# Skipping empty slots, splitting weight casts and moving conversions in a two-stage mixture-of-experts kernel

**Profile.** How to read it: one execution, slowest core, us unless ns; L and a number is a source line. 1 busy time by engine, 2 the same in 40 slices (tenths; PEclk the granted TensorE clock), 3 DMA queues, 4 the chain that set the end, 5 groups by cost and what they waited for, 6 DMA issues and landing times. The chain is left out here.

```text
span 2047.0 us, 30063 instructions; the slowest of 8 cores (1991.3 to 2047.0 us)
## 1 busy us (share of the span) xinstructions
PE 1679.9 (82%) x10299; PEld 836.1 (41%) x10299; DVE 646.9 (32%) x1282; ACT 751.1 (37%) x1564; POOL 509.9 (25%) x454
## 2 busy tenths in 40 slices
PE   1778979997998863688999998879897897879787
PEld 0434434443444422345545553533343343434343
DVE  4282112121221124445554343474221121211121
ACT  2512322232223212266776665512233242423232
POOL 1002111111111112245543343000034333252322
PEclk9898989998999885799999997889899999989899
DMA  9997999999999989379997889982769779598753
GB/s 247 222 124 142 200 197 239 184 205 190 239 178 204 193 191 207 114 124 148 144 148 99 102 100 191 172 88 105 245 157 193 207 163 222 147 174 242 114 106 59
DMA packets 123983, 344.28 MB, mean 168 GB/s; under 512 B 15813, under 2 KB 16069, under 8 KB 119976
## 3 DMA queue, kind: packets, MB, share of 16 engines
q0 software_dynamic: 98832, 221.88, 68.1%
q1 hardware_dynamic: 22792, 111.55, 16.3%
q10 hardware_dynamic: 2192, 8.65, 1.4%
HBM read 402.90 MB, written 138.15 MB: 264 GB/s over the span
## 5 line engine op out<-in xcount | busy, mean ns | idle before, releaser
L574 PE MATMUL bk<-m,m 128*128 128x512 bf16 (+1 forms) x2112 | 442.6, 370 | 32.4 <-ACT m L726 17.2
L591 PE MATMUL bk<-m,m 128*128 128x512 bf16 x1888 | 453.7, 395 | 18.5 <-DVE m L1069 9.1
L574 PEld LDWEIGHTS bk<-m,m 128*128 128x128 bf16 x2112 | 199.2, 99 | 264.7 <-issue 50.4
L591 PEld LDWEIGHTS bk<-m,m 128*128 128x128 bf16 x1888 | 185.6, 101 | 240.4 <-issue 62.3
L726 ACT ACTIVATE m<-bk,m 128x512 bf16<-128x512 f32 (+1 forms) x264 | 172.0, 658 | 254.6 <-PE bk L574 246.4
L1072 DVE TENSOR_SCALAR m<-bk,m 128x512 f32<-128x512 f32 x150 | 109.5, 749 | 468.1 <-PE bk L591 441.2
L1172 POOL DMA_INDIRECT m<-zd,m x105 | 103.6, 986 | 516.9 <-issue 195.4
L798 ACT COPY m<-bk 128x1024 bf16<-128x1024 bf16 x135 | 136.1, 1010 | 184.0 <-PE bk L700 182.9
L1540 PE MATMUL bk<-m,m 128*128 128x256 bf16 (+1 forms) x1088 | 136.7, 283 | 31.5 <-ACT m L1676 16.3
L1181 POOL DMA_INDIRECT out<-m,m x75 | 119.4, 1592 | 166.9 <-DVE m L1072 72.3
L1812 POOL TENSOR_TENSOR m<-m,m 128x768 bf16<-128x768 bf16 x64 | 105.6, 1650 | 197.5 <-DVE m L1789 197.5
(11 more groups left out here) (167 smaller groups left out, 1577.2 us busy)
## 6 DMA issues: line engine op xcount, KB each, us to landing
m<-eW POOLq DMA_DIRECT2D x38, 2048.0 KB, 25.5
m<-wb SPq DMA_DIRECT2D x28, 2048.0 KB, 16.2
wb<-eW POOLq DMA_DIRECT2D x72, 512.0 KB, 11.2
Yd<-m SPq DMA_DIRECT2D x60, 512.0 KB, 8.5
m<-x ACTq DMA_DIRECT2D x4, 2048.0 KB, 22.7
zd<-m SPq DMA_DIRECT2D x32, 256.0 KB, 17.7
wb<-eW POOLq DMA_DIRECT2D x4, 2048.0 KB, 68.5
out<-m SPq DMA_DIRECT2D x16, 512.0 KB
```

Source lines behind the costliest of these rows:

```text
L574: mm = pe.matmul(bank[2 + n % 2][:, 0:w], wt[:, c, dh * P:(dh + 1) * P], XT[:, c, 0:w] if subs[i][2] == 4 else XT5[:, c, :], start=(c == 0 ...
L591: mm = pe.matmul(ybank[q % 3], H[:, c, b * P:b * P + P], wt[:, c, 512 * n:512 * n + 512], start=(c == 0), stop=(c == DC - 1))
```

**Old kernel.**

| what | value |
|---|---|
| time, median of 3 runs | 2028.42 us (2016.46 to 2029.82) |
| profiled execution, time | 2048.5 us |
| profiled execution, span of the slowest core | 2047.0 us |
| spans of the 8 cores | 1991.3 to 2047.0 us |
| granted TensorE clock, by core | 0.927 to 0.936 |
| TensorE busy | 1679.9 us (82%) |
| VectorE, ScalarE, GpSimd busy | 646.9, 751.1, 509.9 us |
| DMA issued by GpSimd: expert weights cast on the way to their slot | 38 of 2048 KB, 25.5 us to landing |
| DMA issued by GpSimd: conversions into `wb` | 72 of 512 KB, 4 of 2048 KB |
| DMA issued by GpSimd: row gathers, scatters | 135, 75 |

**Computes.**

```python
x = x + 0.5 * ffn(layernorm(x))       # first stage
x = x + attention(layernorm(x))       # 16 heads, window of 32 on either side
x = x + 0.5 * ffn(layernorm(x))       # last stage

def ffn(xt):                          # D = H = 1024, E = 15, K = 3
    shared = relu(xt @ sW1 + sb1) @ sW2 + sb2
    probs = softmax(xt @ router_W + router_b)
    top_p, top_i = top_k(probs, 3)
    cw = zeros((n, 15)).at[arange(n)[:, None], top_i].set(top_p)
    h = relu(einsum('nd,edh->neh', xt, eW1) + eb1)
    ye = einsum('neh,ehd->ned', h, eW2) + eb2
    return shared + einsum('ned,ne->nd', ye, cw)
```

**Patch.** An empty slot now gets a row number past the end of `zd`, and the gather skips rows out of bounds, in place of fetching row 0; the row of zeros and the second list of row numbers go. The gathers no longer branch on the expert's count. A weight cast is issued as four DMAs of a quarter each; in the first stage those of an expert's first matrix alternate with gathers, in the last those of both matrices with gathers and scatters. In the last stage, experts 4, 8 and 10 are converted into `wb` after the gathers of the first two experts have been issued; before, expert 10 alone was converted, at the stage's start, and 4 and 8 were cast on their way to the slot. The first `m2` product of an expert or a shared group waits for each of the eight relu results ahead of the matmul that reads it, in place of for the last of them ahead of all.

```diff
@@ -38,7 +38,7 @@
 ZW = D // 2 + NE
 MID = {4: "s2", 9: "s3"}
 
-CONV_1, CONV_A, CONV_3, DIRECT = (12,), (0, 1, 2, 3, 5, 6, 7, 9, 13), (10,), (4, 8, 11, 14)
+CONV_1, CONV_A, CONV_3, DIRECT = (12,), (0, 1, 2, 3, 5, 6, 7, 9, 13), (4, 8, 10), (11, 14)
 
 C_ID, C_UP, C_IO, C_ON = 0, 128, 256, 384
 F_IO, F_VAL, F_INV, F_PIX, F_EPS = 0, 15, 32, 49, 50
@@ -115,8 +115,8 @@
     eb2 = nc.dram_tensor("eb2", [NE, D], F32, kind="ExternalInput").ap()
     out = nc.dram_tensor("out", [TOWN, D], F32, kind="ExternalOutput").ap()
 
-    zd1 = nc.dram_tensor("zd1", [TX + 1, D], BF16).ap()
-    zd3 = nc.dram_tensor("zd3", [TOWN + 1, ZW], F32).ap()
+    zd1 = nc.dram_tensor("zd1", [TX, D], BF16).ap()
+    zd3 = nc.dram_tensor("zd3", [TOWN, ZW], F32).ap()
     wb = nc.dram_tensor("wb", [NE + 1, 2, P, DC * D], BF16).ap()
     Yd1 = nc.dram_tensor("Yd1", [NB1 * P, D], F32).ap()
 
@@ -339,14 +337,18 @@
             sy.dma_start(wb[NE, m - 1], wslot(("p1", "s", m)).rearrange("p c n -> p (c n)")
                          ).then_inc(*swst[m - 1].up("end", 16))
 
-        def issue_w(g, tag, src):
+        def issue_w(g, tag, src, parts=(0, 1, 2, 3)):
             u = units[tag]
-            if before[u] in (units[("p1", "s", 1)], units[("p1", "s", 2)]):
-                g.wait_ge(*swst[before[u] - units[("p1", "s", 1)]].at("end"))
-            if before[u] in last_user:
-                s, key = last_user[before[u]]
-                g.wait_ge(*s.at(key))
-            g.dma_start(wslot(tag), src.rearrange("(c p) n -> p c n", p=P)).then_inc(*wl[slot[u]].up(u, 16))
+            if parts[0] == 0:
+                if before[u] in (units[("p1", "s", 1)], units[("p1", "s", 2)]):
+                    g.wait_ge(*swst[before[u] - units[("p1", "s", 1)]].at("end"))
+                if before[u] in last_user:
+                    s, key = last_user[before[u]]
+                    g.wait_ge(*s.at(key))
+            for k in parts:
+                g.dma_start(wslot(tag)[:, 2 * k:2 * k + 2, :],
+                            src.rearrange("(c p) n -> p c n", p=P)[:, 2 * k:2 * k + 2, :]
+                            ).then_inc(*wl[slot[u]].up(u, 16))
 
 
         def ffn(ps, nch, early, cap, zd, Yd, nblk, subs, load_x, first_w, converted, next_w, split):
@@ -580,7 +582,6 @@
 
                 wt = wslot((ps, subs[i][0], 2))
                 if 0 in blocks:
-                    pe.wait_ge(*hr.at((ps, hseq[("m1", i, 7)])))
                     pe_need_w(pe, (ps, subs[i][0], 2))
                 for b in blocks:
                     for n in range(2):
@@ -659,12 +662,13 @@
                         q = yseq[it]
                         w = cn[groups[g][b]]
                         if b == 0 and n == 0:
-                            pe.wait_ge(*hr.at((ps, hseq[("s1", g, 7)])))
                             pe_need_w(pe, sh_unit(g, 2))
                         if q >= 3:
                             pe.wait_ge(*yev.at((ps, q - 3)))
                         wt = wslot(sh_unit(g, 2))
                         for c in range(DC):
+                            if b == 0 and n == 0:
+                                pe.wait_ge(*hr.at((ps, hseq[("s1", g, c)])))
                             mm = pe.matmul(ybank[q % 3][0:w, :], H[:, c, b * P:b * P + w],
                                            wt[:, c, 512 * n:512 * n + 512], start=(c == 0), stop=(c == DC - 1))
                         mm.then_inc(*m2d.up((ps, "s", g, b, n)))
@@ -828,7 +830,8 @@
                     v.nop().then_inc(*cs.up("split"))
                 if not load_x:
                     v.memset(XW5[:, D // 2:], 0.0)
-                    v.memset(xw[3][:, D // 2:], 0.0)
+                    for t in xw:
+                        v.memset(t[:, D // 2:], 0.0)
                     v.drain()
                 for it in seq:
                     k = it[0]
@@ -1000,7 +1003,7 @@
                                         in1=Sqf[:, :, j].unsqueeze(2).broadcast_to((P, TOPK, P)),
                                         op=ALU.is_equal)
                         v.drain()
-                        v.tensor_scalar_mul(B[:, :, 1, :], B[:, :, 0, :], float(j))
+                        v.tensor_scalar_mul(B[:, :, 1, :], B[:, :, 0, :], float(16 - j))
                         v.drain()
                         v.tensor_scalar_mul(B[:, :, 0, :], B[:, :, 0, :], pix)
                         v.drain()
@@ -1008,21 +1011,12 @@
                     elif k == "idx":
                         v.wait_ge(*abd.at((ps, nch - 1)))
                         v.tensor_scalar(out=tmp.rearrange("p a b -> p (a b)")[:, 0:NBX], in0=invb[:, NBX:2 * NBX],
-                                        scalar1=128.0, scalar2=None, op0=ALU.mult)
+                                        scalar1=-128.0, scalar2=float(TX), op0=ALU.mult, op1=ALU.add)
                         v.drain()
                         v.tensor_tensor(out=idx, in0=tmp.rearrange("p a b -> p (a b)")[:, 0:NBX],
-                                        in1=invb[:, 0:NBX], op=ALU.add)
+                                        in1=invb[:, 0:NBX], op=ALU.subtract)
                         v.drain()
                         v.nop().then_inc(*idr.up(ps))
-                        if not load_x:
-                            far = tmp.rearrange("p a b -> p (a b)")[:, 0:NBX]
-                            v.tensor_scalar(out=far, in0=idx, scalar1=0.0, scalar2=FAR,
-                                            op0=ALU.is_equal, op1=ALU.mult)
-                            v.drain()
-                            v.scalar_tensor_tensor(out=oidx, in0=far, scalar=-1.0, in1=idx,
-                                                   op0=ALU.add, op1=ALU.add)
-                            v.drain()
-                            v.nop().then_inc(*odr.up(ps))
                     elif k == "cw":
                         for q in range(TOPK):
                             dst = cw[:, 0:nch, 0:NE] if q == 0 else tmp[:, 0:nch, :]
@@ -1101,14 +1092,14 @@
                                          ).then_inc(*ld2.up("end", 16))
                 for j in range(nch):
                     sy.wait_ge(*zr.at((ps, j)))
-                    sy.dma_start(zd[P * j + 1:P * j + 1 + cn[j], 0:zw],
+                    sy.dma_start(zd[P * j:P * j + cn[j], 0:zw],
                                  zb[j % nz][0:cn[j], :].bitcast(zdt)).then_inc(*zst[j % nz].up((ps, j), 16))
                     if load_x and j in (9, 13):
                         keep_shared(sy, 1 + (j > 9))
                 if not load_x:
                     load_wb(sy, (ps, 0, 2))
                     sy.wait_ge(*wzr.at(ps))
-                    sy.dma_start(zd[1:TOWN + 1, zw:zw + NE].rearrange("(j p) d -> p j d", p=P),
+                    sy.dma_start(zd[0:TOWN, zw:zw + NE].rearrange("(j p) d -> p j d", p=P),
                                  lg[:, 0:nch, :]).then_inc(*wzs.up(ps, 16))
                     late = [j for j in ofin if j // 4 == ng - 1]
                     for j in ofin:
@@ -1142,7 +1133,7 @@
                     sy.wait_ge(*yst[yb % nys].at((ps, yb)))
 
             def pool_prog(g):
-                cnt = g.alloc_register(f"rows_of_expert_pool_{ps}")
+                last_row = g.snap(g.to_reg((TX if load_x else TOWN) - 1))
 
                 def gather(i, blocks):
                     r, b0, nb = subs[i]
@@ -1153,33 +1144,22 @@
                             g.wait_ge(*tdn.at((ps, tseq[("t", j)])))
                         if not load_x:
                             g.wait_ge(*wzs.at(ps))
-                    if split and blocks[-1] in (0, 3):
-                        g.reg_load(cnt, nint[0:1, r:r + 1])
                     for b in blocks:
                         h = home(i, b)
                         ago = [q for q in range(i) if subs[q][2] == nb]
                         if ago:
                             sg = tev if split else tdn
                             g.wait_ge(*sg.at((ps, tseq[("gt", ago[-1], b)])))
-                        if split and (nb == 1 or b == 3):
-                            with g.If_lt(cnt, (4 * P if nb == 1 else 3 * P) + 1):
-                                g.indirect_dma_start(xrow[h][0:16, :], None, zd, bass.IndirectOffsetOnAxis(
-                                    ap=idx[0:16, b0 + b:b0 + b + 1], axis=0)).then_inc(*gx[h].up((ps, i), 16))
-                            with g.Else():
-                                g.indirect_dma_start(xrow[h], None, zd, bass.IndirectOffsetOnAxis(
-                                    ap=idx[:, b0 + b:b0 + b + 1], axis=0)).then_inc(*gx[h].again(16))
-                        else:
-                            g.indirect_dma_start(xrow[h], None, zd, bass.IndirectOffsetOnAxis(
-                                ap=idx[:, b0 + b:b0 + b + 1], axis=0)).then_inc(*gx[h].up((ps, i), 16))
-
-                last_row = None if load_x else g.snap(g.to_reg(TOWN - 1))
+                        g.indirect_dma_start(xrow[h], None, zd, bass.IndirectOffsetOnAxis(
```

(49 more changed lines are left out.)

**Estimate beforehand.** The prediction took TensorE to bound the kernel, lacking mostly gathered rows. Its terms, 15 + 35 + 7 + 5 - 7 = 55 us, took 2028 to 1973 us, with a range of 1930 to 2016 us.

**After the run.** Run time went up by 1.7%.

The kernel became slower: ratio 1.0173 to the kernel before, 95% interval 1.0125 to 1.022. Four runs took 2054.10, 2054.75, 2073.05 and 2084.22 us, and five of the kernel before 2016.46 to 2030.98 us.

What follows compares the result with a forecast made beforehand.

Steps and rivals of the forecast that it cites:

- the charge of 5 us for the moved conversions: Last stage: six casts, about 79 us from 1396 us, run ahead of the third expert's gather, wanted near 1515: 5 us lost.
- the strongest way to the other side: Last stage: casts stretch to 25 us, third gather lands at 1550, TensorE idles 35 us: 2045 us; over 1% slower: 0.04.
- First stage, 15 us predicted: First expert stage: skipped empty slots and gathers no longer behind a whole cast gain 15 of 46 us idle.
- 35 us for experts 4 and 8 and the quarters: Last stage: no casts for experts 4 and 8, quarters for 11 and 14, gain 35 of 48.4 us of waits.
- 7 for the relu waits: Last stage: the finer relu wait hides most of 8.5 us, a gain of 7 us.
- Router stretch, 5 us predicted: Router stretch: expert 10's conversion leaves it, gaining 5 us where 10.4 us were idle.
- its charges of 7: Losses set against the gains: 5 us for the six moved casts and 2 us for more POOL instructions.

**Why the prediction was wrong.**

I forecast 1973 us, faster by 55; the kernel became 1.7% slower. The main cause is one wait of TensorE, 102 us long (95.4 to 107.6 over the cores), for the gathered rows of the third expert of the last stage. Their gathers stand in GpSimd's queue behind the six whole-matrix conversions of experts 4, 8 and 10 that the change put there: the last conversion landed at 1599.4 us and the first rows at 1600.1. With those conversions back where they were, and all else of the change kept, the kernel took 1985 and 1996 us against 2049 of the kernel before on the same chip; with the moved conversions as the only change to the kernel before it took 2128 and 2134 us and had a wait of 115.6 us.

**The step that failed: the charge of 5 us for the moved conversions.** I had let six casts run from 1396 us, at 13 us each, to about 1475 us, and the third expert's rows be wanted at 1515 us: 40 us to spare. All three numbers were off, and all in the same direction. What that gave was an idle TensorE of 95 to 108 us, where 5 were charged.

- *The start.* It was 1443 us, 47 later. I took the end of routing for the start, but in program order the conversions follow the second expert's gathers, and those wait for buffers that the first expert's transposes set free: GpSimd stood idle for 61.8 us ahead of them. The diff showed this order, the wait for the buffer stands in the gather's own code, and the trace of before has the second expert's gathers at 1461 us, after 65.1 us of idle time, and not at 1396.
- *The price.* The casts ended near 1599 us, 156 us for six or 26 each. My 13 us came from the whole queue's mean, 159 GB/s, over stages with other work. With the queue alone at work the same conversions moved 109 GB/s, and the last five landed 19 to 20 us apart. The first landed 60.6 us after its issue: the second expert's gathers stood ahead of it until 1464 us, and it shared the engines with weight loads. With only expert 10's two at this place, the later one landed 72 us after its issue. The trace of before had a better price: its two conversions in the router stretch were issued together and landed 24.6 and 44.3 us later, over 20 us each.
- *The need.* The rows were wanted at 1492 us, 23 us sooner. The first `m1` matmul of the last stage had come 23 us sooner too, at 1441 us on this core where the core read for the forecast had it at 1464: time gained ahead of that stage, of which the forecast itself had 20 us and which it left out here.

The sum closes: 47 us later and 77 us longer (156 in place of 79) make 124; less the 40 to spare, and 23 more for the earlier need, that is 107 us, the wait measured on core 0. I had named this mechanism as the strongest way to the other side, with 25 us a cast, which was right; but with the forecast's start and need that came to 35 us of idle time only, and the outcome of over 1% slower had a chance of 0.04. A term whose three inputs are all guesses about a queue deserved more than that.

**First stage, 15 us predicted: 28 measured.** The reason was half right. Bytes count, since the queue is full (DMA share 1.03 before, 1.02 after), but a gather behind a whole cast cost nothing that a run showed: with the casts in quarters as the only change the stage stayed at 568.2 us (568.6 before). The size was too small since I priced an empty slot like any other. Packets of gathered rows took 283 ns with empty slots among them and 233 without. That the gain is the empty slots' is by elimination: they were never skipped alone, and 2.3 us may be the finer relu wait in the shared expert.

**Last stage, 35 us for experts 4 and 8 and the quarters, 7 for the relu waits.** Without its stall the last stage would be 521 us long, 29 us under before. The first part was about right: the four experts during which the weights of 4 and 8 were cast before (the 3rd, 4th, 7th and 8th) took 150.2 us together before and 119.6 after, 31 us less. With the moved conversions as the only change they took 123.5 us, and with those put back as they were 150.5, so the gain is that of the casts, and not of the quarters. It is not time that the stall only gave back either, since 13 of the 31 us lie in the 7th and 8th expert, far behind it. Against that, the first two experts lost 8 us beyond the wait itself (155.0 less 102 is 53, before 44.8), and the others gained 7 (329.5 against 336.3), which skipped slots, quarters and finer relu waits have to share. The casts in quarters as the only change gave nothing in this stage (553.9 against 549.9 us). So the sum of 42 was too high. In the waits of TensorE over the last stage, 8.5 us on the relu before the second product were listed before and none is after; what that is worth to the end was not measured by itself.

**Router stretch, 5 us predicted: about 2.5.** From the router to the last stage's first expert the cores took 178.4 us before and 175.9 after, without expert 10's conversion. With that conversion back and the rest of the change kept it was 176.6 us, so it hardly mattered there; 2.5 us is also no more than the same code can differ by.

**The clock.** Its mean fell from about 0.93 to about 0.91, which can look like a cause. It is a consequence: with the conversions put back it was 0.929 to 0.938 over the cores, and after the change TensorE was at 0.51, the 1.2 GHz level, in the 108 us in which it did nothing; in the 20 us after, 0.89; in the next 80, 0.98. By these figures the clock costs at most a few us behind the stall (estimate).

So the gains came (28, 29 and 2.5 us), about 60 in all, where the forecast had 62 before its charges of 7. That the two agree is luck: the first stage gave nearly twice its 15 us and the last a third less than its 42. One stall of 102 us took the gains and 40 us more. The spans agree: their mean over the cores went from 2007 to 2048 us.

**What to carry to other kernels.**

When work is moved into a queue that others use in order, write down three times for the place: when the issuing engine really gets there (what it waits for in program order before it), how long the bytes take at the rate measured for that same kind of transfer, and when the next thing behind them is wanted. Read the last from the timeline as the change will make it, with its own gains in it. Background transfers are best put where the queue has nothing urgent behind them, as expert 10's conversions in the router stretch; that they could also be small and spread out, as this kernel's conversions of 512 KB in the attention stage, was not tried for these. In the first stage, where the queue is full all through, changing its order gave nothing, and the stage shortened with what was taken out of it.

**What the runs showed of the hardware that I had not expected.**

- The empty slots cost more than their share. Skipping the empty slots, which all fetched row 0, took 676 packets of 4096 bytes out of 3840 in the first stage (668 of 8 bytes stand in their place, 10 ns each), and the packets' time on 16 engines fell from 68.0 to 45.7 us. If the others kept their 233 ns, those of empty slots had taken (68.0 - 45.7) x 16 / 676 = 0.53 us each, more than twice as much (an estimate). That it is the common address that makes them slow was not tried by itself.
- A cast was dearer from DRAM to DRAM than into a weight slot, packet by packet. With nothing else at work and the DMA engines full, the conversions took 311 ns (1500 to 1590 us, core 0) for a packet of 2048 bytes and moved 109 GB/s. In the first stage the casts into the weight slots took 217 ns a packet, with gathers and stores beside them and the engines as full; 62 MB in 412 us of the 16 engines' time are 151 GB/s (estimate). What makes the difference was not tried.
